# Clears, transposed slots, three PSUM places and a new schedule of side work in a two-layer mixture-of-experts kernel

### Which function is being tuned?

```python
# layer 0: condition, then a soft mixture of the 2 best of 8 experts
dW = einsum('abc,kaj,kbi,kcij->kij', coeffs, [1,f,f*f], [1,c,c*c], [1,x,x*x])
p = softmax((dW @ Wg + bg) / 5); gates = top-2 of p, normalised
x = x + sum_e gates[e] * (gelu_exact(dW @ W1[e] + b1[e]) @ W2[e] + b2[e])
# layer 1: recurrence over the 128 time steps, then shared expert and the 2 best of 8
h[t] = tanh(x[t] @ Wx + b + h[t-1] @ Wh), h[-1] = cond
p = softmax(layernorm(h) @ gate_w.T); w = top-2 of p, normalised
x = x + silu(h@sWg)*(h@sWu) @ sWd + sum_e w[e] * (silu(h@Wg[e])*(h@Wu[e]) @ Wd[e])
```

### Which lines change?

It has these parts:

- POOL's memset before each scatter is gone, with the wait for it; so is the wait of a layer-1 scatter for the previous one. POOL's second set of condition factors now waits for the first choice of experts.
- Layer 0's hidden product has W1 as its weights and the turned rows as the moving side, in two halves of 128 inner units, so inner units stand on partitions. VectorE copies the slot's W1 to a fixed place (`copy_w1`), two slots ahead; ACT applies gelu straight from PSUM, one instruction for each half, with b1 as bias per partition (b1 comes in as 16 rows of the parameter tile instead of a 1 MB broadcast). Bias addition, turns and their copy are gone. ACT reads the table of experts too.
- Hidden and down products of layer 0 have three PSUM places, and lags are 4, not 5; rows are turned 4 ahead, not 3. As these places lie where the recurrence writes, PE waits for result 70 of 71 before its first input product.
- Block 7's four shared slots are computed the same way, without turns.
- The shared expert's down product in the recurrence: tiles at steps 8, 9, 11, 12 for the first half, 14, 15, 15, 15 for the second.
- Block 7: the first two products of its shared slots come before the gate rows; statistics at slot 4, not 2, and all later steps two or three slots later; a row is turned ahead of its ranks.
- The end: blocks 0 to 2 are summed in twelve half pieces, one after each of the last 11 results, in place of three whole pairs; the last block's results are loaded and added in halves.

```diff
-AHEAD, ACT_LAG, DOWN_LAG = 3, (3, 2), (5, 4)
-STATE_RING, SILU_RING, ACT_RING = 4, 3, 4
+AHEAD, ACT_LAG, DOWN_LAG = (4, 3), 2, (4, 3)
+STATE_RING, SILU_RING, ACT_RING, WEIGHT_RING, WEIGHTS_AHEAD = (6, 4), 3, (8, 4), 3, 2
+DEPTH = 3
...
-PAIR_AT, SILU_AT, DOWN_AT = (((2, 3), (5, 6)), ((8, 9), (11, 12))), (4, 10), ((13, 14), (15, 15))
+PAIR_AT, SILU_AT = (((2, 3), (5, 6)), ((8, 9), (11, 12))), (4, 10)
+DOWN_TILE_AT = (8, 9, 11, 12), (14, 15, 15, 15)
...
-POST_AT = {"logits": 3, "one": 4, "two": 5, "gates": 8, "rows": 9, "ranks": 11, "blocks": 14, "slots": 16}
+POST_AT = {"variance": 4, "logits": 6, "one": 7, "two": 8, "gates": 10, "rows": 11, "ranks": 13, "blocks": 16, "slots": 18}
...
             def send(layer, n, t, k):
...
-                if layer and t and n < SPLIT:
-                    pool.wait_ge(scattered[layer][q][k], 16 * sent)
...
                     for k in range(TOPK):
-                        rest()
                         send(0, g, t, k)
...
             for n in range(1, POOL_FACTORS):
+                if n > 1:
+                    pool.wait_ge(chosen_ready[0], n - 1)
...
+            def gelu(j, e):
+
+                act.wait_ge(up_ready[0], j + 1)
+                if j >= ACT_RING[0]:
+                    act.wait_ge(result_ready[0], j - ACT_RING[0] + 1)
+                for c in range(NC):
+                    chunk = slice(c * P, (c + 1) * P)
+                    ins = nc.scalar.activation(act_col[0][:, j % ACT_RING[0], chunk], up_of(j)[:, chunk], ACT.Gelu,
+                                               bias=pcol[:, bass.ds(e * NC + ROW_B1 + c, 1)])
+                ins.then_inc(slot_act[0], 1)
...
-            def add_bias(j, e):
...
+            def copy_w1(j, e):
+
+                if j >= WEIGHT_RING:
+                    dve.wait_ge(up_ready[0], j - WEIGHT_RING + 1)
+                dve.tensor_copy(slot_w1[:, j % WEIGHT_RING, :], w1[:, bass.ds(e * HID, HID)]).then_inc(weight_ready, 1)
...
-                    gates(1, i - 1, (i - 1) % 3)
+                    if ahead:
+                        gates(1, i - 1, (i - 1) % 3)
+                    else:
+                        gate_values(1, i - 1)
+                        multiply_slot(0)
+                        multiply_slot(1)
+                        gate_rows(1, i - 1, (i - 1) % 3)
...
+            def add_half(piece):
+
+                n, k, half = piece // 4, piece // 2 % TOPK, slice(piece % 2 * BLK // 2, (piece % 2 + 1) * BLK // 2)
...
+                dve.tensor_tensor(base[:, n, half], base[:, n, half], parts[:, n, k, half], ALU.add).then_inc((half_added, summed)[k], 1)
...
-            def hidden_slot(j, e):
+            def hidden_slot(j):
+                if j >= DEPTH:
+                    pe.wait_ge(slot_act[0], j - DEPTH + 1)
+                pe.wait_ge(weight_ready, j + 1)
                 pe.wait_ge(state_ready[0], j + 1)
-                if j >= 2:
-                    pe.wait_ge(biased, j - 1)
-                mm(up_ps[:, j % 2, 0:HID], state0[:, j % STATE_RING, :], w1[:, bass.ds(e * HID, HID)]).then_inc(up_ready[0], 1)
+                for c in range(NC):
+                    chunk = slice(c * P, (c + 1) * P)
+                    ins = mm(up_of(j)[:, chunk], slot_w1[:, j % WEIGHT_RING, chunk], state0[:, j % STATE_RING[0], :])
+                ins.then_inc(up_ready[0], 1)
...
                 for q in range(count + lag):
                     r = q - SHARED_SLOTS
+                    if r >= 0:
+                        for row in rows_at(q):
+                            turn_rows(1, row)
                     if q == POST_AT["ranks"]:
                         pe.wait_ge(state_ready[1], RANKS_ROW - 1)
                         ranks1(last)
-                    if r >= 0:
-                        for row in rows_at(q):
-                            turn_rows(1, row)
...
+            pe.wait_ge(y_ready[0], ALL_SLOTS - 1)
             for k in range(2):
                 rnn_input(0, 0, k)
```

More of the change, by code:

```diff
@@ L421, in load_parts @@
             def load_parts(n):
-                sp.dma_start(parts[:, n, :, :], result_rows[1][n]).then_inc(parts1_in[n], 16)
+                if n < NB - 1:
+                    sp.dma_start(parts[:, n, :, :], result_rows[1][n]).then_inc(parts1_in[n], 16)
+                else:
+                    for half, landed in ((slice(0, BLK // 2), parts1_in[n]), (slice(BLK // 2, BLK), last_half_in)):
+                        sp.dma_start(parts[:, n, :, half], result_rows[1][n][:, :, half]).then_inc(landed, 16)
             def load_weights():
@@ L621, in copy_turned0 @@
                 act.wait_ge(turned[0], j + 1)
-                if j >= STATE_RING:
-                    act.wait_ge(up_ready[0], j - STATE_RING + 1)
-                nc.scalar.copy(state0[:, j % STATE_RING, :], turned_ps[:, j % 2, 0:P]).then_inc(state_ready[0], 1)
-            def gelu(j):
-                act.wait_ge(biased, j + 1)
-                if j >= ACT_RING:
-                    act.wait_ge(act_turned[0], j - ACT_RING + 1)
-                nc.scalar.activation(act_row[:, j % ACT_RING, :], silu_row[:, j % SILU_RING, :], ACT.Gelu).then_inc(slot_act[0], 1)
@@ L638, in slots0, with copy_act @@
+            def copy_act(q):
+                act.wait_ge(act_turned, q - SHARED_SLOTS + 1)
+                if q >= ACT_RING[1]:
+                    act.wait_ge(result_ready[1], q - ACT_RING[1] + 1)
+                nc.scalar.copy(act_col[1][:, q % ACT_RING[1], :], act_turned_ps[:, q % 2, 0:HID]).then_inc(act_copied, 1)
             def slots0():
-                lag, count = ACT_LAG[0], LAYER_SLOTS[0]
-                for j in range(AHEAD):
+                count = LAYER_SLOTS[0]
+                for j in range(AHEAD[0]):
@@ L1047, in gate_result @@
                 row, y = rows[layer][:, r % ROWS_RING, :], y_row[:, s, :]
-                gate, result = row[:, D:D + 1], result_ps[:, q % 2, 0:D]
+                gate, result = row[:, D:D + 1], result_of(layer, q)
                 if layer == 0:
@@ L1198, in slots1, with add_last @@
                     finish(q)
+            def add_half(piece):
+                n, k, half = piece // 4, piece // 2 % TOPK, slice(piece % 2 * BLK // 2, (piece % 2 + 1) * BLK // 2)
+                if piece % 4 == 0:
+                    dve.wait_ge(parts1_in[n], 16)
+                if k:
+                    dve.wait_ge(half_added, 2 * n + piece % 2 + 1)
+                dve.tensor_tensor(base[:, n, half], base[:, n, half], parts[:, n, k, half], ALU.add).then_inc((half_added, summed)[k], 1)
+            def add_last(n):
+                for k, (half, landed) in enumerate(((slice(0, BLK // 2), parts1_in[n]), (slice(BLK // 2, BLK), last_half_in))):
+                    dve.wait_ge(landed, 16)
+                    link(dve.tensor_tensor(base[:, n, half], base[:, n, half], parts[:, n, 0, half], ALU.add))
+                    ins = dve.tensor_tensor(base[:, n, half], base[:, n, half], parts[:, n, 1, half], ALU.add)
+                    if k == 0:
+                        link(ins)
+                ins.then_inc(summed, 1)
             def add_parts(n):
@@ L1255, in _ @@
             sum_table(1)
[L1257 removed]
+            dve.wait_ge(bias_in, 16)
             slots0()
@@ L1262, in _ @@
             slots1()
-            for n in range(len(SUM_AT), NB):
+            for piece in range(LAYER_SLOTS[1] - SUM_FROM, HALF_SUMS):
+                add_half(piece)
+            for n in range(HALF_SUMS // 4, NB - 1):
                 add_parts(n)
+            add_last(NB - 1)
         @block.tensor
@@ L1555, in stream_body @@
                             logits1(i - 1, (2 * k, 2 * k + 1))
-                        for c in range(NC):
-                            for k in range(2):
-                                if s == DOWN_AT[c][k]:
-                                    down1(i - 1, 1 - p, c, (2 * k, 2 * k + 1))
                     if ahead:
@@ L1564, in stream_body @@
                             rnn_input(i + 1, 1 - p, XP_AT.index(s))
+                    if post:
+                        for c in range(NC):
+                            tiles = [t for t in range(NT) if DOWN_TILE_AT[c][t] == s]
+                            if tiles:
+                                down1(i - 1, 1 - p, c, tiles)
                     if i >= SPLIT and s == LAST_RANKS_AT:
```

214 lines of the change are left out of this document (110 added, 104 removed).

### Where does the old version spend its time?

One profiled execution on the slowest core, in us unless ns is written; L12 is line 12 of the kernel. 1 busy time (PEld: TensorE's weight loads), 2 busy tenths in 40 slices (PEclk: granted clock), 3 DMA queues, 4 the chain that ended last, 5 costly groups with the idle time before them and its releaser, 6 DMA issues.

```text
span 462.2 us, 10225 instructions
## 1 busy us (share of the span) xinstructions
PE 398.0 (86%) x2428; PEld 324.8 (70%) x2428; DVE 339.4 (73%) x1299; ACT 206.6 (45%) x660; POOL 307.9 (67%) x369
## 2 busy tenths in 40 slices
PE   3888868366999999999999999997985999999950
PEld 3475635354799999976778888775774888888840
DVE  4788885538788888885767776878689566677782
ACT  1121204040677777754554554553442455555520
POOL 0548888888877777777346666665645777676670
PEclk9898785557799999999999999999898899999985
DMA  5996111113454444263311111112421353333756
GB/s 147 276 328 198 41 42 40 40 44 96 111 145 113 106 116 108 78 193 128 109 63 42 42 42 36 41 42 72 105 62 54 87 136 104 99 94 83 276 159 210
DMA packets 48150, 49.79 MB, mean 108 GB/s; under 512 B 8627, under 2 KB 37246, under 8 KB 47966
## 3 DMA queue, kind: packets, MB, share of 16 engines
q1 hardware_dynamic: 38680, 30.46, 24.5%
q0 software_dynamic: 8640, 17.84, 11.6%
q10 hardware_dynamic: 774, 0.84, 0.6%
HBM read 27.99 MB, written 21.12 MB: 106 GB/s over the span
## 4 chain that ended last, share of the span: by engine, by line
PE 60%; DVE 13%; POOL 12%; issue 6%; DMA 5%; ACT 1%; SPq 1%; DVEq 0%; POOLq 0%; ACTq 0%
PE banks L1271 49%; POOL regions L519 9%; PE banks L1275 8%; PE banks L1360 3%; POOL pause L509 3%; DMA parts<-results 3%; DMA results<-y_row,y_dest 1%; DMA base<-in_x 1%; POOL results L553 1%; DVE y_row L1053 1%; DVE act_row L1151 1%; DVE state_lo L1144 1%; DMA regions<-parts,pos 1%; ACT wgu_hi L617 0%; DVE blocks L978 0%
## 5 line engine op out<-in xcount | busy, mean ns | idle before, releaser
L553 POOL DMA_INDIRECT results<-y_row,y_dest x142 | 138.1, 973 | 56.9 <-issue 33.2
L519 POOL DMA_INDIRECT regions<-first_w,pos x64 | 62.9, 983 | 45.9 <-ACT hT L654 30.6
L519 POOL DMA_INDIRECT regions<-parts,pos x64 | 65.0, 1016 | 18.0 <-POOL pause L509 18.0
L654 ACT ACTIVATE hT<-banks,pcol 128x32 f32<-128x32 f32 x128 | 36.9, 288 | 52.9 <-PE banks L1271 52.3
L636 ACT COPY act_col<-banks 128x256 f32<-128x256 f32 x146 | 54.0, 370 | 11.0 <-PE banks L1275 10.1
L713 ACT ACTIVATE silu_row<-banks 128x256 f32<-128x256 f32 x75 | 28.8, 384 | 63.8 <-PE banks L1271 63.1
L1275 PE MATMUL banks<-const_sb,act_row 128*128 128x128 f32 x292 | 56.8, 277 | 0.0
L1271 PEld LDWEIGHTS banks<-hT,wh 128*128 128x128 f32 x256 | 39.2, 188 | 23.3 <-ACT hT L654 19.9
L1275 PEld LDWEIGHTS banks<-const_sb,act_row 128*128 128x128 f32 x292 | 41.7, 143 | 18.3 <-issue 1.8
L1151 DVE TENSOR_TENSOR act_row<-silu_row,banks 128x256 f32<-128x256 f32 x75 | 31.4, 420 | 28.8 <-ACT silu_row L713 26.1
L1271 PE MATMUL banks<-hT,wh 128*128 128x32 f32 x256 | 50.3, 279 | 0.0
(11 more groups left out here) (192 smaller groups left out, 855.1 us busy)
## 6 DMA issues: line engine op xcount, KB each, us to landing
parts<-results SPq DMA_DIRECT2D x16, 512.0 KB, 5.0
hT<-regions SPq DMA_DIRECT2D x71, 65.0 KB, 2.1
wgu<-regions SPq DMA_DIRECT2D x71, 65.0 KB, 1.9
results<-y_row,y_dest POOLq DMA_INDIRECT x142, 2.3
base<-in_x SPq DMA_DIRECT2D x12, 128.0 KB, 3.1
out<-base SPq DMA_DIRECT2D x20, 64.0 KB
regions<-const_sb SPq DMA_DIRECT2D x18, 65.0 KB
first_w<-in_L_ffn_W SPq DMA_DIRECT2D x1, 1024.0 KB, 8.1
```

The lines of the kernel that those rows point to most:

```text
L519: pool.indirect_dma_start(regions[layer], bass.IndirectOffsetOnAxis(ap=poss[layer][q][:, t, k:k + 1], axis=0), hrows[layer][:, q, t, k, :] ...
L553: pool.indirect_dma_start(results[layer], bass.IndirectOffsetOnAxis(ap=y_dest[:, s:s + 1], axis=0), y_row[:, s, :], None).then_inc(results ...
L654: nc.scalar.activation(hT[:, hcols(n, step_col(s), B)], rnn_ps[:, p, step_col(s):step_col(s) + B], ACT.Tanh, bias=pcol[:, ROW_CB:ROW_CB + ...
```

### How long did it take before?

| | us |
|---|---|
| runs | 463.61, 466.99, 469.23 (median 466.99) |
| profiled execution | 464.02, of which span 462.2 |
| PE busy in the span | 398.0 (86%) |
| VectorE, POOL, ACT busy | 339.4, 307.9, 206.6 |
| chain that ended last | PE 60%, DVE 13%, POOL 12%, issue 6%, DMA 5% |

### What did the forecast say?

POOL's scatters and sends, spaced by clears, were taken to bound layer 0. Terms -23.1 - 3.1 + 1.6 - 3.2 - 1.2 = -29.0 took 464.02 to 435.0; 3.0 for the median gave 438 us, range 428 to 456.

### Faster or slower?

Run time went down by 5.6%.

| | before | after |
|---|---|---|
| median of the runs, us | 465.77 (463.61 to 469.23) | 440.16 (436.66 to 442.32) |
| profiled execution, us (span) | 464.02 (462.2) | 436.66 (434.8) |
| PE, VectorE, POOL, ACT busy, us | 398.0, 339.4, 307.9, 206.6 | 378.5, 328.4, 280.2, 196.8 |

The ratio is 0.944, with a 95% interval of 0.934 to 0.953: 25.6 us between the medians, 27.4 between the two spans. The forecast was 438 (435.0 for the profiled execution, which took 436.66).

What follows compares the result with a forecast made beforehand.

Steps and rivals of the forecast that it cites:

- Part 1: Layer 0 front: without clears, scatters at 1.26 us for 1.57; slot 4's product at 109.9 for 119.46; -9.6 us.
- Part 2: Layer 0 slots: sends start at 113.0, PE takes 0.99 us a slot, first recurrence step at 183.1; -23.1 us so far.
- rival C: Layer 0 slots: PE waits more and falls to the low clock, 2.0 us a slot; 501 us; chance 0.04.
- I take 3.0: Between block 0's sum and the first recurrence step: 3.0 us, where it is 3.2 in the kernel before.
- Part 3: Recurrence: spreading the down product shortens six blocks by 0.5 each, -3.1 us in all; late POOL costs +1.6 once.
- the stall: Recurrence, block 1: POOL's late inverse deviation delays VectorE's second product and stalls PE's down product; +1.6 us, once.
- Part 4: Layer 1's shared slots: earlier products 1.4 us, later statistics 0.8, rows turned ahead of ranks 1.0; -3.2 us.
- Part 5: End: half additions fit VectorE's free time, last sends come sooner, the last load is split; -1.2 us.
- A: Layer 0 sends: VectorE's weight copy takes POOL's time, each send becomes 1.54 us; 456 us; chance 0.11.
- B: Layer 0 scatters: clears are not what spaces them, 1.57 us stays; median 457 us; chance 0.12.
- D: Recurrence and layer 1: spreading gains nothing and the layer 1 changes only move stalls; 443 us; chance 0.15.

Runs made afterwards that it cites:

- one: The kernel before the change with only POOL's clears before the row scatters of both layers taken out; 457.69 us, ratio 0.982.
- two: The changed kernel with clears and their waits put back before every layer 0 row scatter and the last 16 of layer 1; 455.96 us, ratio 0.976.
- seven: The changed kernel with 22 unread products of 512 columns on PE where it idles before block 0's sum; 437.37 us, ratio 0.936.
- three: The changed kernel with VectorE's copy of each slot's weights made twice, the second into memory nobody reads; 441.75 us, ratio 0.945.
- four: The changed kernel with the recurrence's shared down product together again at steps 13, 14 and 15, not spread; 440.91 us, ratio 0.944.
- five: The changed kernel with VectorE's first two shared-slot products again behind block 6's gate rows and positions; one execution, 441.62 us.
- six: The changed kernel with block 7's statistics, choice, ranks and second table two slots earlier again; one execution, 445.37 us.
- nine: The changed kernel with layer 1's second table made in five pieces at slots 18 to 22, not one at 18; 435.16 us, ratio 0.930.
- eight: The changed kernel with 20 filling products, remaining layer 0 work done before block 0's sum, and inverse deviation two sends before the last; 436.54 us, ratio 0.933.

### Why was the prediction right, and where its sum was not?

- **Part 1, no clears: -9.6 forecast for slot 4, -12.3 measured.** Scatters at 1.26 us, as forecast. The 40th scatter begins at 80.50 and the copy of block 7's rows comes at 82.88; forecast 84.5, with PE as the releaser. It still waits for the DMA, PE's turn being done at 81.3 already. The path over VectorE and PE that I carried over at its old length got shorter: ACT's old wait had left PE idle for 4.09 us ahead of the turn at 71.12, and PE had worked behind it at half clock. That turn takes 0.66 us for 1.09 now and the logits behind it 0.96 for 1.72. The last mask is at 85.56 (forecast 88.6), the table's last cast at 94.46 (97.7). The extra gain brought nothing: POOL's last scatter ends at 113.21 (112.6) and sets the first send at 113.51 (113.0).
- **Part 2, the slots: right up to the sum, 2.1 us short behind it.** 47th send 171.99 (171.2), sum of block 0 ready at 180.36 (180.1). Copy 0.311 (0.28), two gelu halves in 0.63 us (0.50 to 0.74), PE's slot 1.00 (0.99), clock 1.00 through the slots: rival C did not come up. That POOL sets the end and PE's 15.6 us serve to keep out of its way is what experiments one and two show. The term that failed is the last one, "I take 3.0" from the sum to the first step: it took 4.86, since PE, idle for as long before, came back at half clock. Experiment seven gave 1.55 of the 1.86 us back by filling, and experiment three shows the same 4.41 us to the first tanh with no filling and hardly a wait; 0.3 stays unexplained. The price of such a wait varies: with 4.0 to 5.6 us idle in experiments four, five, six and nine it was 5.4 to 6.3 us to the first tanh (5.96 here). First step 185.22, forecast 183.1. I had noted the same effect behind the 3.45 us wait of the earlier trace rows and did not carry it to a wait that the change itself makes.
- **Part 3, recurrence: -3.1 for the spread, +1.6 for the stall.** Blocks of 13.15 for 13.55 (13.05 forecast): the steps are 0.88 where I had 0.82 to 0.93, but six of them are, 14 and 15 among them. Block 7, for which I had 0.1, takes 0.37 us more than before; as it takes 0.33 more with the product together too (experiment four), the spread itself costs it next to nothing. Without the fall of the clock the stage is 2.2 us shorter, not 3.1; with it (1.66 us in this execution) 0.5. The stall in block 1 did not come: VectorE waited 0.41 us for POOL, harmlessly. It was right all the same. The distance from the first tanh to the start of the inverse deviation was 17.95 us here, and where it was more, step 14 grew: 19.2 us gave 0.75 (experiments eight and nine), 20.5 gave 2.0 (seven); 19.5 in experiment two gave nothing, as its block 0 was itself 2.9 us longer. With my first step at 183.1 it would have been about 20. The late first step hid the late POOL, and two errors of 2.1 and 1.6 stood against each other.
- **Part 4, layer 1: -3.2 forecast, -4.6 measured.** The early products brought 2.7 for 1.4 (five), again by the clock. The statistics brought 0 for 0.8 (six). The other 1.9, for which I had 1.0 for the rows turned ahead of the ranks, was not taken apart. The wait of 3.45 us is there as forecast, two slots later, at 3.49.
- **Part 5, end: -1.2 forecast, -1.3 measured.** From the issue of the last loads to the last addition's end it is 6.71 us for 6.90, so the split load brought 0.2 and the half sums the rest.
- **Rivals.** A fell with three, B with one, C with the clock of 1.00 in the slots. D, that spreading gains nothing and part 4 only moves its stalls, is partly true: spreading brings nothing that the medians tell from noise, though 2.5 us in the steps against the same kernel without it, and part 4 brought 4.6. In A's sum, 70 spaces of 0.28 us between the first and the last send are 19.6 us, not 18.6; the forecast doesn't use it.

Errors up to the last tanh: +2.1 (clock), -1.6 (no stall), +0.9 (spread), +1.7 (fall of the clock), 3.1 together; then -1.4 and -0.1. That is how 435.0 became 436.7: it came that near in part because errors of either sign stood against each other.

### What carries over to other kernels?

When two engines lie close together, price each part of a change with the other both done and undone: here 8.8 and 3.0 us alone made 21.0 together (up to 4 of which may be one execution's late front). Each wait of PE that is made or removed can have a second price, the clock of the work behind it. Here it was nothing for a wait of 1.20 us (experiment three), 1.55 us for one of 4.86, 4.8 us for one of 8.69 (two), and 1.5 us where a wait grew from 0.56 to 1.83 (five). And a stage gained by one engine should be followed to the next thing that a second engine owes it, as POOL's inverse deviation. A long run of VectorE's work that stops PE once can be cut into pieces of a slot's free time: that was worth more (3.5 us) than starting it two slots earlier (0).

### What did the runs show of the hardware that was not expected?

- **A copy waits for a send, not the send for the copy.** In the changed kernel, of 59 copies behind the first send the eight that began 0.55 to 0.72 us into a send took 0.34 to 0.50 us, and ended 1.05 to 1.12 us behind its start; all others took 0.28 to 0.35. The sends beside these eight took 0.95 to 0.96. The same shows with the copies doubled. The Trainium skill, "SBUF — State Buffer", section "SBUF: two separate sides", has an exclusive lock between the two, by which whoever starts first blocks the other: the trace agrees that a copy can be held by a send, but not that it is held for the whole of it: a copy that begins in the first 0.50 us of a send takes about 0.3 us beside it, so only the last part of a send keeps VectorE out. Its warning that an fp32 copy starves such sends isn't borne out here, with at most 0.024 us a send.
- **The clock after a wait.** 4.86 us idle, then 0.50 from 180 to 184 us; 8.69 us idle, then half clock up to 211 us, six steps; 5.1 us filled with products whose result nobody reads (experiment seven), and the clock stays at 1.00. That an idle array drops to half rate is also in the Trainium skill, "TensorE: Matmul & The Clock Gate", section "Part 1: The HAM clock gate". What it costs depends on what comes next: the turn and the input product took 1.7 and 1.8 times as long (1.08 for 0.63 us, 1.84 for 1.03), the serial steps of the recurrence 1.6 times (1.28 for 0.79).
- **The clock under full load.** With PE busy 2.00 of 2.00 us in each stretch from 268 to 276 us, its mean over the two stretches from 270 us was 0.60 and 0.55: half clock for about 3 us, and 1.00 before and behind. No run shows why.
